# Ternary weights summed beside the block-scaled weights and made in six steps of the attention over tokens

### What does this kernel compute?

```python
def bit_linear(x, w, b):
    ...
    gamma_w = jnp.clip(jnp.mean(jnp.abs(w)), 1e-05, None)
    w_dq = jnp.clip(jnp.round(w / gamma_w), -1.0, 1.0) * gamma_w
    ...
x = x + jnp.tanh(g_xattn[0]) * _L0_xattn_ref(_layernorm(x, axis=-1), ctx_2048, ctx_2048, ...)
x = x + jnp.tanh(g_ffn[0]) * _L0_ffn_ref(_layernorm(x, axis=-1), L0_ffn_w_gate, L0_ffn_w_up, L0_ffn_w_down)
x = x + jnp.tanh(g_xattn[1]) * _L1_xattn_ref(_layernorm(x, axis=-1), ctx_2048, mask_SxS2_bc0, mask_BxS2_bk0, ...)
x = x + jnp.tanh(g_ffn[1]) * _L1_ffn_ref(_layernorm(x, axis=-1), L1_ffn_gate_w, L1_ffn_gate_b, ...)
```

### What does the change do?

`prepare_ternary_weights` is gone. The sum of the absolute values of each matrix is made in `prepare_mx_weights`: with each of its twelve tiles one chunk of ternary weights is loaded, ScalarE takes its absolute value, and TensorE adds it with four matmuls against ones in PSUM; VectorE reduces three sums at last and makes the means and their reciprocals. The PSUM tile of the transposes is now one instead of two. The twelve chunks are loaded a second time in the attention over tokens, two in each of the steps 0, 1, 2, 13, 14 and 15, into the buffers of two weights that have been split already. ScalarE multiplies by the reciprocal of the mean and adds a constant that rounds (`raise_chunk`, slots 6 and 10), GpSimd clamps in place (`clamp_chunk`), ScalarE takes the constant off and writes bf16 (`keep_chunk`, slots 11 and 15). The ternary weights stay in SBUF through the attention. The host lays the three matrices out as twelve chunks, transposed as before.

```diff
-        ps = [m.ps(f"ps{i}", [P, W // P, A * P], BF16) for i in range(2)]
-        names = """idl idc lifted mag power flip inv mult expo unit rest round clip wide dq tr ev""".split()
+        chunk = m.sb("chunk", [P, N], F32)
...
+        ps = m.ps("ps", [P, W // P, A * P], BF16)
+        ps_sum = [m.ps(f"ps_sum{i}", [P, W], F32) for i in range(2)]
...
+                if t >= 1:
+                    sp.wait_ge(s["sized"], t)
+                sp.dma_start(chunk[:], later[t]).then_inc(s["chunkld"], 16)
+
...
-                load(t)
+            load(1)
+            load(2)
+            for t in range(T):
+                load_chunk(t)
+                if t + 3 < T:
+                    load(t + 3)
...
+            def add_sums(k):
+                dve.wait_ge(s["added"], per * (k + 1))
+                nc.vector.tensor_reduce(total[:, k:k + 1], ps_sum[k % 2][:], axis=AX.X, op=ALU.add
+                                        ).then_inc(s["total"], 1)
...
                 rounding(t)
+                if t > per and t % per == 1:
+                    add_sums(t // per - 1)
+            add_sums(M - 1)
+            dve.wait_ge(s["total"], M)
+            nc.vector.tensor_scalar(gammas[:, 0:M], total[:], 1.0 / (P * N * per), 1e-5, ALU.mult, ALU.max
+                                    ).then_inc(s["mean"], 1)
+            dve.wait_ge(s["mean"], 1)
+            nc.vector.reciprocal(gammas[:, M:2 * M], gammas[:, 0:M]).then_inc(s["gamma"], 1)
...
+            def add_chunk(t):
+                k, c = t // per, t % per
+                pe.wait_ge(s["sized"], t + 1)
+                if c == 0 and k >= 2:
+                    pe.wait_ge(s["total"], k - 1)
+                for n in range(N // W):
+                    last = nc.tensor.matmul(ps_sum[k % 2][:], ones[:], size[:, W * n:W * n + W],
+                                            start=(c == 0 and n == 0), stop=(c == per - 1 and n == N // W - 1))
+                last.then_inc(s["added"], 1)
...
             for t in range(T):
...
                 last.then_inc(s["tr"], 1)
+                add_chunk(t)
...
                 nc.scalar.activation(outs[k][:, n * c:n * c + n, A * P * r:A * P * (r + 1)],
-                                     ps[t % 2][:], ACT.Copy).then_inc(s["ev"], 1)
+                                     ps[:], ACT.Copy).then_inc(s["ev"], 1)
...
                 if t >= 1:
                     keep(t - 1)
+                act.wait_ge(s["chunkld"], 16 * (t + 1))
+                if t >= 1:
+                    act.wait_ge(s["added"], t)
+                nc.scalar.activation(size[:], chunk[:], ACT.Abs).then_inc(s["sized"], 1)
             keep(T - 1)
-
...
-def prepare_ternary_weights(nc, mats, outs, gammas):
...
     stack_q, stack_k, od_dram, rec_dram = scratch
+    M = len(ternary)
+    CHUNKS = later.shape[0]
+    PER = CHUNKS // M
+    CW = later.shape[2]
+    FULL = (0, 1, 2, B - 3, B - 2, B - 1)
+    EACH = CHUNKS // len(FULL)
...
+        raw = [wf[k][:].rearrange("p c n -> p (c n)") for k in "qo"]
...
+        def chunks_of(b):
+
+            return [EACH * FULL.index(b) + i for i in range(EACH)] if fixed(b) and b in FULL else []
...
                 sp.dma_start(chunks(x_out, b), xr[:]).then_inc(s["store"], 16)
+
+            def load_chunk(i):
+                if i < 2:
+                    after("wsplit", 4)
+                after("tern", i - 1)
...
                     values_out(b, 0)
+                if fixed(b) and b == 0:
+                    for i in range(2):
...
                     write_q(b + 2, 1)
+                for i in chunks_of(b):
+                    if i + 2 < CHUNKS:
...
+            def raise_chunk(i):
+                k = i // PER
+                act.wait_ge(s[f"rawld{i % 2}"], 16 * (i // 2 + 1))
+                nc.scalar.activation(raw[i % 2], raw[i % 2], ACT.Identity, bias=magic[:, 0:1],
+                                     scale=gammas[:, M + k:M + k + 1]).then_inc(s["raised"], 1)
+
+            def keep_chunk(i):
+                k, c = i // PER, i % PER
+                act.wait_ge(s["clamped"], i + 1)
+                flat = ternary[k][:].rearrange("p k n -> p (k n)")
+                nc.scalar.activation(flat[:, CW * c:CW * c + CW], raw[i % 2], ACT.Identity, bias=magic[:, 1:2]
+                                     ).then_inc(s["tern"], 1)
+
             def step(b, par):
+                made = chunks_of(b)
                 for t in range(SLOTS):
                     if has(b):
                         exponentials(b, t)
+                    if made and t in (6, 10):
+                        raise_chunk(made[(t - 6) // 4])
+                    if made and t in (11, 15):
+                        keep_chunk(made[(t - 11) // 4])
                     if t == 0 and has(b - 1):
                         values_copy(b - 1, 3)
                     if t in (2, 3) and has(b + 2):
...
+            def clamp_chunk(i):
+                pool.wait_ge(s["raised"], i + 1)
+                nc.gpsimd.nop().then_inc(s["turn"], 1)
+                nc.gpsimd.tensor_scalar(raw[i % 2], raw[i % 2], MAGIC + 1.0, MAGIC - 1.0, ALU.min, ALU.max
+                                        ).then_inc(s["clamped"], 1)
...
@@ -2353,8 +2393,12 @@
                     split_q(b + 2, 0)
                 if has(b + 3):
                     deviation(b + 3)
+                if made:
+                    clamp_chunk(made[0])
                 if has(b + 2):
                     split_q(b + 2, 1)
+                if made:
+                    clamp_chunk(made[1])
                 if has(b + 3):
                     split_context(b + 3, 1 - par)
 
...
-        prepare_mx_weights(nc, [ap["L0_w_gate"], ap["L0_w_up"], ap["L0_w_down"]], ws, ap["ident"])
+        prepare_mx_weights(nc, [ap["L0_w_gate"], ap["L0_w_up"], ap["L0_w_down"]], ws, ap["ident"], later, gammas)
...
+    ternary = weights(lasting, "ternary")
     attention_over_tokens(
...
-    with ExitStack() as ctx:
-        ws = weights(ctx, "ternary")
-        gammas = ctx.enter_context(nc.sbuf_tensor("gammas", [P, 3], F32))
-        prepare_ternary_weights(nc, [ap["L1_gate_w"], ap["L1_val_w"], ap["L1_out_w"]], ws, gammas)
-        int8_ffn(nc, x3, out, ws, ap["ident"], ap["g_ffn"][1:2], gammas,
...
+    int8_ffn(nc, x3, out, ternary, ap["ident"], ap["g_ffn"][1:2], gammas,
+             [ap["L1_gate_b"], ap["L1_val_b"], ap["L1_out_b"]])
```

More of the change, by code:

```diff
@@ L730, in spread, with prepare_mx_weights @@
     return ap.unsqueeze(2).broadcast_to([P, ap.shape[1], BLOCK])
-def prepare_mx_weights(nc, mats, outs, ident_in):
+def prepare_mx_weights(nc, mats, outs, ident_in, later, gammas):
     W, A = 512, 4
@@ L740, in prepare_mx_weights @@
     NB = N // BLOCK
+    M = len(mats)
+    per = T // M
     with ExitStack() as ctx:
@@ L756, in prepare_mx_weights @@
         ps_b = m.ps("ps_b", [P, N], F32)
-        ps = [m.ps(f"ps{i}", [P, W // P, A * P], BF16) for i in range(2)]
-        names = """idl idc lifted mag power flip inv mult expo unit rest round clip wide dq tr ev""".split()
+        chunk = m.sb("chunk", [P, N], F32)
+        size = m.sb("size", [P, N], F32)
+        ones = m.sb("ones", [P, P], F32)
+        total = m.sb("total", [P, M], F32)
+        ps = m.ps("ps", [P, W // P, A * P], BF16)
+        ps_sum = [m.ps(f"ps_sum{i}", [P, W], F32) for i in range(2)]
+        names = """idl idc lifted mag power flip inv mult expo unit rest round clip wide dq tr ev
+            chunkld sized added total mean gamma""".split()
         s = {n: m.sem(n) for n in names}
@@ L770, in load, with load_chunk @@
                 sp.dma_start(wt[t % 3][:].rearrange("p (a n) -> p a n", a=A), src).then_inc(s_load[t % 3], 16)
+            def load_chunk(t):
+                if t >= 1:
+                    sp.wait_ge(s["sized"], t)
+                sp.dma_start(chunk[:], later[t]).then_inc(s["chunkld"], 16)
             load(0)
             sp.dma_start(ident_f[:], ident_in).then_inc(s["idl"], 16)
-            for t in range(1, T):
-                load(t)
+            load(1)
[4 more added lines that the diff above has]
+                    load(t + 3)
         @block.vector
         def _(dve):
+            nc.vector.memset(ones[:], 1.0)
             nc.vector.memset(lift[:], -ROUND_AT_1).then_inc(s["lifted"], 1)
@@ L843, in _ @@
                 pe.wait_ge(s["dq"], t + 1)
-                if t >= 2:
-                    pe.wait_ge(s["ev"], t - 1)
+                if t >= 1:
+                    pe.wait_ge(s["ev"], t)
                 for a in range(A):
                     for n in range(W // P):
-                        last = nc.tensor.transpose(ps[i][:, n, P * a:P * a + P], wq[i][:, W * a + P * n:W * a + P * n + P],
+                        last = nc.tensor.transpose(ps[:, n, P * a:P * a + P], wq[i][:, W * a + P * n:W * a + P * n + P],
                                                    ident[:])
                 last.then_inc(s["tr"], 1)
+                add_chunk(t)
         @block.scalar
@@ L875, in _ @@
                     keep(t - 1)
```

(55 more changed lines are left out.)

### What did one profiled run look like?

How to read it: one execution, slowest core, us unless ns; L and a number is a source line. 1 busy time by engine, 2 the same in 40 slices (tenths; PEclk the granted TensorE clock), 3 DMA queues, 4 the chain that set the end, 5 groups by cost and what they waited for, 6 DMA issues and landing times. The chain is left out here.

```text
span 2884.7 us, 52698 instructions
## 1 busy us (share of the span) xinstructions
PE 2375.7 (82%) x15697; PEld 950.6 (33%) x15768; DVE 2096.3 (73%) x4149; ACT 1694.2 (59%) x2466; POOL 1343.2 (47%) x1219
## 2 busy tenths in 40 slices
PE   2899999999995116999974999999999730799998
PEld 0222222222221013444432333333433210455554
DVE  3888888888881796888866776767676418788885
ACT  1578787787874355888861554545555400566675
POOL 6657667676611333555523233333423210566664
PEclk7899999999997557999996999999999965899999
DMA  4446566575632311222114444444444332112111
GB/s 123 114 141 167 144 168 147 154 167 146 161 87 68 125 59 45 66 65 65 62 53 129 110 124 136 120 136 132 132 131 126 92 131 109 65 62 65 58 65 48
DMA packets 271805, 310.23 MB, mean 108 GB/s; under 512 B 39664, under 2 KB 182704, under 8 KB 270384
## 3 DMA queue, kind: packets, MB, share of 16 engines
q1 hardware_dynamic: 271664, 308.59, 37.3%
HBM read 195.70 MB, written 95.42 MB: 101 GB/s over the span
## 5 line engine op out<-in xcount | busy, mean ns | idle before, releaser
L588 DVE TENSOR_REDUCE a_mx<-a_ps_m 128x2 f32<-128x1024 f32 x512 | 621.1, 1223 | 146.7 <-PE a_ps_m L416 145.1
L506 ACT ACTIVATE a_pt<-a_ps_s 128x512 f32<-128x512 f32 x1024 | 556.6, 598 | 184.1 <-PE a_ps_s L430 180.6
L2237 DVE CUSTOM_DVE_ANT_0 c_ps_m<-c_ps_m,c_hide 128x256 f32<-128x256 f32 x1024 | 403.5, 457 | 213.0 <-PE c_ps_m L2037 192.7
L2140 ACT ACTIVATE c_pt<-c_ps_s 128x1024 f32<-128x1024 f32 x256 | 262.3, 1025 | 296.4 <-PE c_ps_s L2054 296.0
L430 PE MATMUL a_ps_s<-a_qst,a_kst 49*128 49x512 f16 x1024 | 267.4, 391 | 16.0 <-ACT a_pt L506 12.4
L440 PE MATMUL a_ps_o<-a_pt,a_vt 128*32 128x512 f32 x2048 | 277.2, 613 | 0.8 <-ACT a_pt L506 0.4
L416 PE MATMUL a_ps_m<-a_kst,a_qst 48*128 48x512 f16 x1024 | 235.6, 388 | 10.2 <-DVE a_mx L588 10.1
L1662 POOL TENSOR_TENSOR fint_it<-fint_g,fint_v 128x512 f32<-128x512 f32 x128 | 163.2, 1275 | 140.8 <-ACT fint_g L1503 106.6
L1282 POOL TENSOR_TENSOR fmx_it<-fmx_it,fmx_inv 128x2560 f32<-128x2560 f32 (+2 forms) x35 | 144.8, 4137 | 175.5 <-DVE fmx_inv L1220 175.5
L430 PEld LDWEIGHTS a_ps_s<-a_qst,a_kst 49*128 49x128 f16 x1024 | 73.0, 93 | 373.2 <-ACT a_pt L506 347.2
L2067 PE MATMUL c_ps_o<-c_pt,c_vt 128*32 128x256 f32 x2048 | 164.7, 394 | 0.5 <-ACT c_pt L2140 0.5
(11 more groups left out here) (220 smaller groups left out, 4916.4 us busy)
## 6 DMA issues: line engine op xcount, KB each, us to landing
a_values<-a_od SPq DMA_DIRECT2D x64, 256.0 KB, 2.3
c_values<-c_od SPq DMA_DIRECT2D x64, 256.0 KB, 2.9
a_qst<-a_stack_q SPq DMA_DIRECT2D x192, 64.0 KB, 4.4
a_kst<-a_stack_k SPq DMA_DIRECT2D x192, 64.0 KB, 4.5
c_qst<-c_stack_q SPq DMA_DIRECT2D x192, 64.0 KB, 2.3
a_x_t<-x SPq DMA_DIRECT2D x16, 512.0 KB, 5.6
a_c_t<-ctx SPq DMA_DIRECT2D x16, 512.0 KB, 5.8
a_swp_q<-a_raw_q SPq DMA_DIRECT2D x64, 128.0 KB, 2.1
```

The lines of the kernel that those rows point to most:

```text
L506: nc.scalar.activation(pt[k % 2][:, 2 * pr + e, :], ps_s[e][:], ACT.Exp, scale=SCALE).then_inc(s["ex"], 1)
L588: nc.vector.reduce_max(mx[:, qc, c, :, j % PR], ps_m[r % 2][:], axis=AX.X).then_inc(s["red"], 1)
L2140: nc.scalar.activation(pt[t % 2][:], ps_s[:].rearrange("p e (r n) -> p (e r) n", n=S), ACT.Exp, scale=SCALE).then_inc(s["ex"], 1)
L2237: last = nc.vector.tensor_tensor_reduce(at, at, hide[par][:, qc, :], 1.0, HIDE, ALU.add, ALU.max, mx[:, qc, c, e, j % PR:j % PR + 1])
```

### How long did it take before?

| what | us |
|---|---|
| time, median of 3 | 2888.37 |
| lowest and highest | 2880.05 and 2896.08 |
| time of the profiled execution | 2887.19 |
| its span | 2884.7 |
| TensorE busy | 2375.7 |
| VectorE busy | 2096.3 |
| ScalarE busy | 1694.2 |
| GpSimd busy | 1343.2 |

### Faster or slower?

The kernel now needs 0.8% less time.

The kernel became faster, but by less than half of what was forecast: 2864.20 us as the median of nine runs (2857.86 to 2872.96) beside 2889.07 us of the kernel before (nine runs, 2875.56 to 2896.08). The ratio is 0.992 with an interval of 0.9905 to 0.9935. The forecast was 2833 us with a range of 2812 to 2858 us.

A forecast was written before the change was run, and what follows sets the result against it. The serial stage was taken to lie wholly on the path, with VectorE pacing the block-scaled weights and ScalarE mostly absorbing its attention jobs: 2888 - 82 + 7 + 20 = 2833 us, range 2812 to 2858 us.

The forecast's parts named there:

- The removed stage: Serial stage, VectorE busy 71.9 of 82 us, every other block waiting for it: all 82 us go.
- The sums beside the block-scaled weights: Block-scaled weights' block: added work fits under VectorE; three reductions and the last chunk's matmuls, reduction and reciprocal stay, +7 us.
- the 2.7 to 5.5 us reckoned from small ones: Block-scaled weights: four full f32 matmuls take about 2.7 us at full clock, 5.5 us at half clock, under VectorE.
- The jobs of ScalarE and GpSimd: Attention over tokens: slots 6, 10, 15 absorb 2 us jobs; slot 11 waits for GpSimd, scores slip 2 to 3 us.
- the 20 us put on this block: Attention over tokens: slot 11 slips, loads ahead of the values' chain and first loads together, +20 us over six steps.
- The loads: Attention over tokens: 1 MB loads just before the values' DRAM chain, 1 to 2 us a step, some microseconds in step 0.

The follow-up runs named there:

- the jobs alone: Changed kernel with ten of twelve chunk loads in the attention over tokens left out (first two stay), all raises, clamps and keeps kept; 2827.23 us.
- neither: Changed kernel without the ten chunk loads behind the first two and without raises, clamps and keeps, zeros as ternary weights; 2817.16 us.
- the loads alone: Changed kernel with all twelve chunk loads but no raises, clamps or keeps, ternary weights filled with zeros by GpSimd; 2846.27 us.

### Why was the prediction wrong?

**The removed stage: right.** Forecast was that all of the 82 us stage lies on the path and goes. From the last store of the attention over tokens to the first normalised rows of the ternary net it is 105.0 us before and 24.8 us after, 80.2 us less.

**The sums beside the block-scaled weights: right in mechanism, 7 us forecast, 3.5 us found.** VectorE kept the pace (108.5 of 112 us busy) and ScalarE's absolute values fitted beneath, 1.90 us each. The full f32 matmuls took 55.5 us for 48, so 4.6 us a chunk, inside the 2.7 to 5.5 us reckoned from small ones. The 3.5 us are no larger than what two executions differ by in code that wasn't touched (5.6 us).

**The jobs of ScalarE and GpSimd: right in size, not in every place.** The forecast was that in each of six steps ScalarE, which is to take the rounding constant off the first chunk in slot 11, waits 2 to 3 us because GpSimd clamps that chunk late, and that the other slots absorb their jobs. The trace has that wait in three of the six steps, 1, 2 and 13, with 2.5, 2.8 and 2.6 us; in the others GpSimd was done in time. The job in slot 15 wasn't absorbed: it moved the next step's exponentials by 1.4 us in the steps 0 to 2. The whole of the jobs costs 10 us when the loads are out of the way (2827.23 us with the jobs alone, 2817.16 us with neither), within the 20 us put on this block.

**The loads: the step that failed.** The attention over tokens was to grow by 20 us and grew by 57.8 us, 736.3 to 794.1 us from its first to its last exponential. The forecast saw the place, two 1 MB loads just ahead of the values' chain over DRAM, whose end, the output projection, TensorE already awaits, and put "1 to 2 us a step on that". For this one wait the size was nearly right: from the first to the last exponential TensorE waited 24.4 us for the projection's input before and 34.2 us after, 9.8 us more, or 2 us for each of the five steps that follow a pair of loads. But it was the only path that the forecast gave to late values, and it isn't the main one. The values stand behind the loads in one queue: the four transfers issued within 2 us land in the order of issue. In the five steps the time from the issue of the values to that of the denominators grew from 4.0, 3.3, 3.1, 4.2 and 2.3 us to 8.0, 10.5, 8.6, 9.4 and 8.6 us, 28 us in all. Three costs of this had no term in the forecast:

- SyncE waits in program order, so the row of shifts behind the chain goes out late too. TensorE waited 0.5 us for it before and 11.3 us after.
- ScalarE can't empty the next values into their tile before the last ones have landed. TensorE never waited for that copy before; it did for 5.7 us after, and for 15.9 us with the loads alone and no jobs.
- TensorE's clock stood longer at its lower level. It was busy for 693.9 us before and 712.2 us after with the same matmuls, at a granted clock of 0.97 and 0.95. The jobs have a part in this: 698.6 us with the jobs alone, 704.0 us with the loads alone, 692.1 us with neither.

With the loads alone the kernel took 2846.27 us, with neither 2817.16 us, a difference of 29 us. In the profiled executions of the two the attention over tokens differs by 39.6 us, and the four costs sum to 40.6 us (9.1 for the projection's input, 3.7 for shifts, 15.9 for the copy, 11.9 of busy time; other waits were 1 us less). With the jobs beside the loads TensorE waits less for the copy, since ScalarE comes to it later, and 11.6 us more than before for exponentials. Step 3, which has no job in any kernel, took 57.4 us with the loads alone and 47.8 us with neither.

**The main cause** of the missing gain is therefore the place of the loads in the queue, not their bytes and not the jobs. With the same twelve loads and all jobs, but each later load issued clear of the last values (one of a pair earlier in the step, behind the row of shifts, the other in the next step with jobs, behind the spread reciprocals), the kernel took 2830.35 us against 2864.20 us. That is 3 us below the 2833 us forecast, and 3 us above the kernel without the ten later loads (2827.23 us): 34 of the 37 us that these loads cost are a matter of order.

That the kernel with the loads moved comes out next to 2833 us is in part luck, since it is not the kernel that the 2833 us were worked out for: in the 20 us put on this block stood a part for loads ahead of the values, which it doesn't have.

Loads and jobs cost 29.1 and 10.1 us one by one and 47.0 us together by the medians, 8 us more than their sum. This is not shown to be a cost of its own: in the profiled executions the attention over tokens grows by 39.6 and 13.2 us one by one and by 51.9 us together, and the times of one kernel lie up to 17 us apart in four runs.

What also stays open is whether the values would be as late behind loads on another queue, where the same DMA engines would be shared without the order of one queue. It wasn't tried; the runs show only that clear of the loads in time they are not late. And how much of the clock's part comes from which wait isn't separated.

### What carries over to other kernels?

A load that nobody waits for still has a place in a queue. Before putting bulk transfers in, look at what is issued next on that queue: two megabytes ahead of a small transfer that begins a chain over DRAM held it back by 4 to 7 us here. Then follow every user of that small transfer, not only the one whose wait is already visible: the end of its chain, what the same queue issues behind the chain, and whoever wants its source buffer back. Here the visible wait was 9.8 us of the loss, and those that had hardly waited before made up 16.5 us. In a software pipeline, put such loads behind the chain's last issue or well before its first, even if their own consumer then waits a little: 16.3 us of waits on an engine with slack cost about 3 us, while the same loads ahead of the chain cost 37 us.

### What did the runs show of the hardware?

- TensorE's clock fell after short waits. In the kernel after TensorE waits 2.70 us for the row of shifts until 1708.5 us; the window 1704 to 1708 us has a granted clock of 1.00, the window 1708 to 1713 us 0.73. The next projection of twelve matmuls took 2.74 us, where the same one in the slot before took 1.48 us. A granted share of 0.5, as in the 82 us stage of the kernel before, is the lower of the two levels, 1.2 of 2.4 GHz.
- Over the whole attention over tokens this was no small thing: 18.3 us more of busy time for the same 5766 matmul records, with the granted clock at 0.95 instead of 0.97.
- A 256 KB store to DRAM landed 3.1 us after its issue when 512 KB stood ahead of it in the queue, and 10.3 us after when two 1 MB loads and the 512 KB did.
- GpSimd clamped 128 x 2048 f32 in place in 1.89 us, less than the 2.1 us worked out from the conversion of 1024 numbers to f16 in 1.04 us. ScalarE's pass over the same tile took 2.08 us with a scale and bias from memory and 2.00 us with the bias alone and bf16 out.
- At the mixed clock of the weights' block (0.81 granted from 964 to 1076 us) one 128 x 128 by 128 x 512 f32 matmul took 1.16 us and stands in the trace as two records.
